# A graph attention layer on one core: the weights' DMA queue, the row squares, the maximum and the order of mask and low half are rearranged

## The chip, the core and the metric

The kernel runs on one core of a Trainium2 chip. A core has five engines with instruction streams of their own, which wait for each other by semaphores: TensorE (PE in the profile; PEld is its weight load), VectorE (DVE), ScalarE (ACT), GpSimd (POOL) and SyncE (SP). Sixteen DMA engines move data between HBM and the on-chip memory SBUF; products of PE land in PSUM. The metric is the device time of one execution in microseconds, the median of several runs.

## The reference

Input `x` has 4096 rows of 128 numbers, `adj` is a 4096 x 4096 matrix of int32 that holds 0 or 1. Cut to what matters:

```python
h = maximum(layernorm(x), 0)
logx = logmap0(h)                       # a scale per row: arccosh of column 0 over the norm of the rest
Wx = logx[:, 1:] @ W_gcn
h_in = logmap0(proj(expmap0([0, Wx])))  # again a scale per row, from the norm of the row of Wx
hh = h_in @ W_att
e = hh @ a_att[:128] + (hh @ a_att[128:]).T
att = softmax(where(adj > 0, e, -9e15), axis=1)
emb = proj(elu(att @ hh))
x + expmap0(sigmoid(logmap0(emb)))
```

In a row of the softmax the first term of `e` is constant and cancels. So the kernel needs one weight per source row, `p = exp(t - max t + 60)` with `t` the second term, and then for every target row the sum of `p * h_in` over its neighbours, divided by the sum of `p`. Multiplying with `W_att` is left until after that sum.

## The kernel before, in words

**The head.** SP loads `x` in four groups of eight blocks (a block is 128 rows; line 257), then `W_att`, `a_att` and `W_gcn` (lines 261 to 265). DVE goes group by group: statistics (576), the mean (578, 580), and `z = max(x - mean, 0)` (583), which it signals in eight quarters of four blocks (`z_done`). PE transposes each quarter, ACT copies the transposed blocks out of PSUM (846), PE multiplies them with the weights, and ACT copies the product `H` (831). POOL squares `z` quarter by quarter (527), and DVE sums those squares (603). From the sums DVE and ACT work out the scale of every row in a long chain of small operations on 128 x 32 numbers (606 to 694): logarithms and exponentials on ACT, the rest on DVE, each waiting for the one before. Squares of the rows of `H` (634 on DVE for the quarters 4 to 7, 838 on ACT for 0 to 3) enter that chain at line 661. Then come `t`, its maximum and minimum over each partition (699, 700), their transposes on PE (980, 981), one maximum over both (704), a matmul that spreads the two results over all partitions (984), the exponent's shift (707), the test whether the range of `t` is too wide for this way of computing (709 to 713, the flag `wide`), `p` on ACT (899), its bf16 form `w_bf` (717) and the factor `f` (721).

**The main loop.** The adjacency comes from HBM in 64 tiles of 1 MB of int32, numbered 0 to 63, which POOL's DMAs turn into bf16 on the way (512 KB in SBUF; lines 514 and 517). There are 36 slots for them; the loads of a new tile wait until PE has finished the one that held the slot (549), and 14 of the slots hold the head's scratch at first, so that their loads wait for points of the head. POOL issues all loads in the order of their numbers. DVE masks every tile in place: entry > 0 becomes the weight of its source row (737). PE multiplies the tile with the rows of `H`, which are kept as a high and a low f16 half (999); ACT makes the high half (905), DVE the low one (747), both during the first 16 tiles.

**Chunks and tails.** The targets are cut into five chunks: three wide ones (0 to 2) of 16 tiles each (tiles 0 to 15, 16 to 31, 32 to 47) and two slim ones of 8 tiles (48 to 55, 56 to 63). When PE is through with a chunk, ACT copies the sums out (447), PE multiplies with `W_att` (496, tile `Z`), and DVE and ACT work through the tail of the chunk in nine stages (function `tail_vector`), which end in the result rows (335) and a store by SP (270). The tables `WIDE_STAGES` and `SLIM_STAGES` say after which mask of the next chunk DVE does which stage. For the tail of chunk 2, for instance, stage 0 (343) comes after the mask of tile 50, stage 1 (349, 353) after that of tile 51, stages 2 to 4 after tile 52. DVE executes its instructions strictly in the order in which they are written: a mask whose tile has not landed holds up the tail stage that is written behind it.

Of the kernel before, what the change touches and what calls it, by code (L numbers as in the profile page):

```python
# [25 lines left out]
N, D = 4096, 128  # L26
P = 128
NB = N // P
# [10 lines left out]
FREE = SLOTS - 14  # L39
UNITS = 2 * WIDE_N + SLIM_N  # L40
QB = HALF // P
QN = NB // QB
ACT_SQUARES = 4
HSUM_TILE = 1
# [40 lines left out]
def build(nc, x, adj_t, w_gcn, w_att, a2, out):  # L85
# [7 lines left out]
    with ExitStack() as ctx:  # L93
# [160 lines left out]
        def _(eng):  # L254
# [247 lines left out]
        def _(eng):  # L502
# [31 lines left out]

            eng.wait_ge(tp_done, QN)
# [16 lines left out]
        def _(eng):  # L554
# [68 lines left out]
            settle()  # L623
            mul(c["zq"][:, :], c["zq"][:, :], c["rstd"][:, :])
# [13 lines left out]
            for u in range(ACT_SQUARES, QN - 2):  # L638
                square_H(u)
# [10 lines left out]
            for u in range(QN - 2, QN):  # L650
                square_H(u)
# [6 lines left out]
            settle()  # L658

            eng.wait_ge(sqH_done, QN)  # L660
            mul(c["n2"][:, :], c["r"][:, :], c["wq"][:, :])
            settle()
            mul(c["n2"][:, :], c["n2"][:, :], c["r"][:, :])
# [40 lines left out]
            eng.tensor_reduce(out=gmm[:, :], in_=misc[0:1, 0:2 * P].rearrange("o (a p) -> o a p", a=2),  # L704
                              axis=AX.X, op=ALU.max).then_inc(gmm_done, 1)
# [3 lines left out]
            step(eng.tensor_copy(spread[:, :], misc[:, 257:258]))  # L709
            settle()  # L710
            step(eng.tensor_tensor(spread[:, :], misc[:, 256:257], spread[:, :], op=ALU.add))
            settle()
            eng.tensor_scalar(out=wide[:, :], in0=spread[:, :], scalar1=RANGE_LIMIT, scalar2=None,
                              op0=ALU.is_gt).then_inc(wide_done, 1)
# [8 lines left out]
            settle()  # L723

            def mask_tile(tile, source_blocks):

                s = tile % SLOTS
                if tile < TILES - 1:
                    eng.wait_ge(raw_in[s], 16 * (tile // SLOTS + 1))
                if len(source_blocks) == 2:  # L730
                    parts = [(slice(0, 2), j, b) for j, b in enumerate(source_blocks)]
                else:
                    parts = [(i // 2, i % 2, b) for i, b in enumerate(source_blocks)]
                for h, j, b in parts:
                    if tile == TILES - 1:
                        eng.wait_ge(last_in[h], 16)
                    ins = eng.tensor_scalar(out=rawv[:, s, h, j, :], in0=rawv[:, s, h, j, :],  # L737
                                            scalar1=0.0, scalar2=w_bf[:, b:b + 1], op0=ALU.is_gt, op1=ALU.mult)
                    if tile == TILES - 1:
                        ins.then_inc(last_masked, 1)  # L740
                if tile < TILES - 1:
# [75 lines left out]
        def _(eng):  # L817
# [23 lines left out]
            U = QN  # L841
            eng.preload_act_table_set("natural_log_exp_and_others")
# [14 lines left out]
            copy_w(wgT[:, :], misc[:, P:2 * P], wT_mm, 2, wT_copied)  # L857
            copy_zT(0)
            copy_w(wg[:, 0:1], misc[:, 1:2], v_mm, 2, v_copied)
            copy_zT(1)  # L860
            copy_zT(2)
            for u in range(U):
                if u + 3 < U:
                    copy_zT(u + 3)
                copy_H(u)
                if u == U - 3:
                    eng.wait_ge(variance_ready, 1)
                    step(eng.activation(c["lv"][:, :], c["ve"][:, :], ACT.Ln), "ln_ve")
                    own("ln_ve")
                    step(eng.activation(c["r0"][:, :], c["lv"][:, :], ACT.Exp, scale=-0.5), "rstd0")  # L870
            for u in range(ACT_SQUARES - 1):
                square_H(u)
# [4 lines left out]
            square_H(ACT_SQUARES - 1)  # L877
            eng.wait_ge(acosh1_ready, 1)
            step(eng.activation(c["acosh1"][:, :], c["w"][:, :], ACT.Ln, bias=1.0), "acosh1")
            eng.wait_ge(n2_ready, 1)  # L880
# [57 lines left out]
        def _(eng):  # L938
# [39 lines left out]

            eng.wait_ge(tmm_done, 2)
            nc.tensor.transpose(misc[0:1, 0:P], tmm[:, 0:1], ident[:, :])  # L980
            nc.tensor.transpose(misc[0:1, P:2 * P], tmm[:, 1:2], ident[:, :]).then_inc(tmmT_done, 1)
            eng.wait_ge(gmm_done, 1)
            eng.wait_ge(const_done, 3)
            nc.tensor.matmul(misc[:, 256:258], ones_row[:, :], gmm[:, :], start=True, stop=True).then_inc(gmm_all, 1)
            eng.wait_ge(wide_done, 1)
# [18 lines left out]
            for m in range(WIDE_N):  # L1004
                if m >= 2:
                    eng.wait_ge(tail_act, (m - 2) * NA + A["acc1"])
                for k in range(WT):
                    tile(m * WT + k, (2 * k, 2 * k + 1), [acc[:, m % 2, 0, :], acc[:, m % 2, 1, :]])
                    if m == 1 and k == HSUM_TILE:
                        eng.wait_ge(hsum_done, 1)  # L1010
# [77 lines left out]
```

## Time and profile before

| what | value |
|---|---|
| runs | 196.77 us median of 3 (194.39 to 196.84) |
| profiled execution, its own time | 196.67 us |
| its span from first to last instruction | 194.6 us |
| busy: PE, DVE, ACT, POOL | 137.3, 150.5, 94.5, 49.5 us |
| granted TensorE clock, mean | 0.906 |
| read from HBM, written | 69.34 MB, 2.10 MB |

Times within the trace count from the start of the span. Between span and the execution's own time lie 2.1 us that the trace does not cover. A share of busy time says little on what sets the end, since this kernel has stages with different limits; for that one reads which wait ends last.

### The profile page before, as it was taken

What the parts mean: (1) busy time and instruction counts of PE and PEld (TensorE: products, weight loads), DVE (VectorE), ACT (ScalarE), POOL (GpSimd) and SP (SyncE); (2) the same over time, 40 slices, a digit from 0 to 9 for tenths busy, and PEclk for the clock granted to TensorE, in tenths of its full rate; (3) what the DMA queues carried; (4) which work ended last, traced back from release to release, by engine and by line L of the source; (5) the groups of instructions that cost most, each with busy time, mean ns of one, the idle gap of its engine ahead of it and who ended that gap; (6) DMA issues with size and microseconds to landing.
All of it is one profiled execution on the core that took longest, in us unless ns stands there. A gap on an engine that the chain in (4) does not pass through costs nothing.

```text
span 194.6 us, 2453 instructions
## 1 busy us (share of the span) xinstructions
PE 137.3 (71%) x672; PEld 72.3 (37%) x684; DVE 150.5 (77%) x578; ACT 94.5 (49%) x328; POOL 49.5 (25%) x85
## 2 busy tenths in 40 slices
PE   0076780011999999999999999999993738898000
PEld 0075680001344444464444644444641315344000
DVE  0999999966999999449879597369487593987763
ACT  2035579248999000156850576710456930665480
POOL 2899940922132354813340000000000000000000
PEclk9999997555699999999999999999999996999755
DMA  5999999999999999999999999999999999910101
GB/s 170 333 215 212 211 216 214 215 214 212 212 215 215 213 216 211 215 213 213 214 213 214 264 215 210 215 214 216 258 216 214 215 213 243 219 21 2 57 2 57
DMA packets 11263, 38.07 MB, mean 196 GB/s; under 512 B 1518, under 2 KB 1902, under 8 KB 11246
## 3 DMA queue, kind: packets, MB, share of 16 engines
q0 software_dynamic: 9360, 33.56, 86.0%
q1 hardware_dynamic: 1886, 4.33, 6.4%
q8 instruction: 6, 0.10, 0.2%
q14 instruction: 11, 0.09, 0.1%
HBM read 69.34 MB, written 2.10 MB: 367 GB/s over the span
## 4 chain that ended last, share of the span: by engine, by line
PE 55%; DVE 30%; ACT 8%; issue 2%; DMA 2%; another core or an unknown queue 0%; DVEq 0%; ACTq 0%
PE acc L999 50%; DVE raw L583 6%; PE Z L496 4%; DVE raw L576 3%; DVE raw L737 3%; DVE y L353 2%; DVE raw L603 2%; DMA xs<-in_x_dram 2%; DVE raw L569 2%; DVE raw L634 2%; DVE xs L335 2%; ACT L482 1%; ACT E L455 1%; ACT y L474 1%; DVE E L349 1%
## 5 line engine op out<-in xcount | busy, mean ns | idle before, releaser
L999 PE MATMUL acc<-raw,split 128*128 128x512 bf16 x500 | 114.3, 386 | 13.3 <-DVE raw L737 12.6
L999 PEld LDWEIGHTS acc<-raw,split 128*128 128x128 f16 x512 | 50.3, 99 | 74.6 <-issue 11.2
L737 DVE TENSOR_SCALAR raw<-raw,w_bf 128x1024 bf16<-128x1024 bf16 (+1 forms) x160 | 58.7, 427 | 7.7 <-DMA raw<-in_adj_t_dram 7.7
L514 POOL DMA_DIRECT2D raw<-in_adj_t_dram x63 | 39.2, 630 | 50.4 <-PE acc L999 32.7
L455 ACT ACTIVATE E<-y 128x127 f32<-128x127 f32 x44 | 13.1, 298 | 6.6 <-DVE y L353 6.5
L451 ACT ACTIVATE E<-Z,s_rden 128x128 f32<-128x128 f32 x32 | 8.8, 379 | 11.6 <-DVE s_rden L343 11.6
L447 ACT ACTIVATE accS<-acc,faint 128x512 f32<-128x512 f32 (+1 forms) x10 | 5.5, 600 | 16.4 <-PE acc L999 16.4
L343 DVE RECIPROCAL s_rden<-Z 128x4 f32<-128x4 f32 (+1 forms) x10 | 1.8, 178 | 12.6 <-PE Z L496 12.6
L583 DVE TENSOR_SCALAR raw<-xs,raw 128x128 f32<-128x128 f32 x32 | 11.4, 438 | 0.1
L905 ACT ACTIVATE split<-H,c_f 128x128 f16<-128x128 f32 x32 | 10.7, 395 | 0.9 <-DVE c_f L721 0.9
L892 ACT ACTIVATE H<-H,c_gr 128x127 f32<-128x127 f32 x32 | 10.7, 392 | 0.5 <-DVE c_gr L694 0.5
L980 PE MATMUL misc<-ident,raw 128*1 128x128 f32 x1 | 0.4, 373 | 14.4 <-DVE raw L700 14.4
L576 DVE BATCH_NORM_STATS2 raw<-xs 128x6 f32<-128x128 f32 x32 | 6.5, 274 | 5.1 <-DMA xs<-in_x_dram 5.1
L747 DVE SCALAR_TENSOR_TENSOR split<-H,c_f,split 128x128 f16<-128x128 f32 x32 | 9.8, 347 | 0.8 <-ACT split L905 0.8
L353 DVE SCALAR_TENSOR_TENSOR y<-Z,s_rden,E 128x128 f32<-128x128 f32 x32 | 9.2, 346 | 0.4
L912 ACT ACTIVATE faint<-misc 128x1 f32<-128x1 f32 x1 | 0.2, 173 | 19.1 <-PE misc L1011 19.1
L496 PEld LDWEIGHTS Z<-wa,accS 128*128 128x128 f32 x64 | 8.4, 203 | 1.9 <-ACT accS L447 1.1
L496 PE MATMUL Z<-wa,accS 128*128 128x128 f32 x64 | 8.5, 286 | 0.6 <-ACT accS L447 0.6
L335 DVE SCALAR_TENSOR_TENSOR xs<-y,s_F,xs 128x127 f32<-128x127 f32 x32 | 8.8, 347 | 0.0
L474 ACT ACTIVATE y<-y,s_f 128x128 f32<-128x128 f32 x28 | 8.7, 391 | 0.0
L527 POOL TENSOR_TENSOR raw<-raw 128x512 f32<-128x512 f32 x8 | 8.5, 1057 | 0.4 <-DVE raw L583 0.4
L455 ACT ACTIVATION_READ_ACCUMULATOR E<-y 128x1 f32 x44 | 8.3, 188 | 0.0
(132 smaller groups left out, 135.6 us busy)
## 6 DMA issues: line engine op xcount, KB each, us to landing
raw<-in_adj_t_dram POOLq DMA_DIRECT2D x63, 512.0 KB, 49.2
xs<-in_x_dram SPq DMA_DIRECT2D x4, 512.0 KB, 5.7
out_dram<-xs SPq DMA_DIRECT2D x3, 512.0 KB, 7.9
raw<-in_adj_t_dram POOLq DMA_DIRECT2D x2, 256.0 KB, 71.0
out_dram<-xs SPq DMA_DIRECT2D x1, 256.0 KB, 2.0
out_dram<-xs SPq DMA_DIRECT2D x2, 128.0 KB, 2.1
wa<-in_w_att_dram SPq DMA_DIRECT2D x1, 64.0 KB, 6.5
raw<-in_w_gcn_dram SPq DMA_DIRECT2D x1, 55.6 KB, 5.2
```

Of the source, the lines that this page charges most:

```text
L335: ins = eng.scalar_tensor_tensor(out=rows[:, b, 1:D], in0=sig[:, b, 1:D], scalar=s["F"][:, b:b + 1], in1=rows[:, b, 1:D], op0=ALU.mult, op ...
L353: ins = eng.scalar_tensor_tensor(out=y[:, b, :], in0=Z_block(n, b), scalar=s["rden"][:, b:b + 1], in1=E[:, b, :], op0=ALU.mult, op1=ALU.max)
L455: ins = eng.activation(sq[:, b, 1:D], source[:, b, 1:D], ACT.Square, accum_out=s[sums][:, b:b + 1])
L474: ins = eng.activation(sig[:, b, :], y[:, b, :], ACT.Sigmoid, scale=s["f"][:, b:b + 1])
L496: last = nc.tensor.matmul(Z_block(n, b), accS[:, b * P:(b + 1) * P], wa[:, :], start=(b == blocks[0]), stop=(b == blocks[-1]))
L514: eng.dma_start(raw[:, s, :], adj_t[tile]).then_inc(raw_in[s], 16)
L576: step(eng.bn_stats(stats[:, b, :], xs[:, b, :]))
L583: ins = eng.tensor_scalar(out=z[:, b, :], in0=xs[:, b, :], scalar1=c["mean"][:, b:b + 1], scalar2=0.0, op0=ALU.subtract, op1=ALU.max)
L737: ins = eng.tensor_scalar(out=rawv[:, s, h, j, :], in0=rawv[:, s, h, j, :], scalar1=0.0, scalar2=w_bf[:, b:b + 1], op0=ALU.is_gt, op1=ALU. ...
L892: ins = eng.activation(H[:, b, 1:D], H[:, b, 1:D], ACT.Copy, scale=c["gr"][:, b:b + 1])
L905: ins = eng.activation(hi[:, b, :], H[:, b, :], ACT.Copy, scale=c["f"][:, b:b + 1])
L999: ins = nc.tensor.matmul(banks[h], part[:, b, :], m, start=(part is hi and b == 0), stop=(part is lo and b == NB - 1))
```

## The change

Five things are rearranged; no size of a tile, a slot or a chunk changes.

- The four DMAs of the weights are issued by ScalarE at the start of its stream and no longer by SyncE behind the loads of `x`.
- The squares of `z` leave POOL. ACT computes those of the first five quarters (function `square_z`) with their sums, between its copies; DVE computes the other twelve blocks (new line 591), and its four reductions are gone. POOL issues its first 22 loads without squares between them; behind the sixth it sets up `wa`.
- DVE's squares of `H` stand at three places rather than two, the last with eight blocks behind a product `r * r` that now comes ahead of them; ACT's come one quarter ahead of each logarithm and two behind the last.
- Only the maximum goes through PE and DVE at once; the minimum follows behind it, and the test of the range stands behind the second tile's low half (function `flag`).
- In the first 16 tiles, the mask is written ahead of the low half, not behind it.

```diff
+ACT_Z_SQUARES = 5
...
             for g in range(XG):
                 load_x(g)
-            eng.dma_start(wa[:, :], w_att).then_inc(att_in, 16)
-            eng.dma_start(a2s[:, :], a2).then_inc(att_in, 16)
-            eng.wait_ge(zero_done, 1)
-            eng.dma_start(wg[1:WG_SPLIT + 1, 1:P], w_gcn[0:WG_SPLIT]).then_inc(gcn_in, 16)
-            eng.dma_start(wg[WG_SPLIT + 1:P, 1:P], w_gcn[WG_SPLIT:]).then_inc(gcn_in, 16)
...
-            for u in range(QN):
-                B = slice(u * QB, (u + 1) * QB)
-                for tile in range(FIRST_LOADS + 2 * u, min(FIRST_LOADS + 2 * u + 2, FREE)):
-                    load(tile)
-                eng.wait_ge(z_done, u + 1)
-                eng.tensor_tensor(sqz[:, B, :], z[:, B, :], z[:, B, :], op=ALU.mult).then_inc(sqz_done, 1)
...
+            for tile in range(FIRST_LOADS, FREE):
+                load(tile)
             eng.wait_ge(tp_done, QN)
             eng.wait_ge(roots_ready, 1)
...
+            eng.wait_ge(wide_done, 1)
             for tile in range(FREE + 12, SLOTS):
...
-            for g in range(XG):
-                G = slice(g * GB, (g + 1) * GB)
-                eng.wait_ge(sqz_done, 2 * g + 2)
-                step(eng.tensor_reduce(out=c["zq"][:, G], in_=sqz[:, G, 1:D], axis=AX.X, op=ALU.add))
+            for b in range(ACT_Z_SQUARES * QB, NB):
+                step(eng.scalar_tensor_tensor(out=sqz[:, b, 1:D], in0=z[:, b, 1:D], scalar=1.0, in1=z[:, b, 1:D],
+                                              op0=ALU.mult, op1=ALU.mult, accum_out=c["zq"][:, b:b + 1]))
...
+            mul(c["n2"][:, :], c["r"][:, :], c["r"][:, :])
+            for u in range(ACT_SQUARES + 2, QN):
+                square_H(u)
+            settle()
...
-            eng.tensor_reduce(out=gmm[:, :], in_=misc[0:1, 0:2 * P].rearrange("o (a p) -> o a p", a=2),
-                              axis=AX.X, op=ALU.max).then_inc(gmm_done, 1)
+            eng.tensor_reduce(out=gmm[:, 0:1], in_=misc[0:1, 0:P], axis=AX.X, op=ALU.max).then_inc(gmm_done, 1)
...
             for k in range(WT):
+                mask_tile(k, (2 * k, 2 * k + 1), signal=False)
+                if k == 0:
+                    eng.wait_ge(f_ready, 1)
                 eng.wait_ge(hi_done, k + 1)
                 for b in (2 * k, 2 * k + 1):
-                    eng.scalar_tensor_tensor(out=lo[:, b, :], in0=H[:, b, :], scalar=c["f"][:, b:b + 1],
-                                             in1=hi[:, b, :], op0=ALU.mult, op1=ALU.subtract)
-                mask_tile(k, (2 * k, 2 * k + 1))
+                    ins = eng.scalar_tensor_tensor(out=lo[:, b, :], in0=H[:, b, :], scalar=c["f"][:, b:b + 1],
+                                                   in1=hi[:, b, :], op0=ALU.mult, op1=ALU.subtract)
+                ins.then_inc(masked, 1)
+                if k == 1:
+                    flag()
...
+            def square_z(u):
+                eng.wait_ge(z_done, u + 1)
+                for b in range(u * QB, (u + 1) * QB):
+                    ins = eng.activation(sqz[:, b, 1:D], z[:, b, 1:D], ACT.Square, accum_out=c["zq"][:, b:b + 1])
+                ins.then_inc(sqz_done, 1)
```

How the instructions stand, DVE at the start of the main loop, before (`c_f` is `f`; `split` holds both halves of `H`; a wait stands in brackets):

```order
L717 TENSOR_SCALAR w_bf<-c_p 128x32 [waits prep_act]
L719 RECIPROCAL raw<-w_bf 128x32 [waits prep_dve]
L721 SCALAR_TENSOR_TENSOR c_f<-c_p,raw 128x32 [waits prep_dve]
L747 SCALAR_TENSOR_TENSOR split<-H,c_f,split 128x128 [waits hi_done,f_ready]
L747 SCALAR_TENSOR_TENSOR split<-H,c_f,split 128x128
L737 TENSOR_SCALAR raw<-raw,w_bf 128x2x512 [waits raw_in0]
L737 TENSOR_SCALAR raw<-raw,w_bf 128x2x512
```

and the same place of the changed kernel:

```order
L702 TENSOR_SCALAR w_bf<-c_p 128x32 [waits prep_act]
L704 RECIPROCAL raw<-w_bf 128x32 [waits prep_dve]
L706 SCALAR_TENSOR_TENSOR c_f<-c_p,raw 128x32 [waits prep_dve]
L730 TENSOR_SCALAR raw<-raw,w_bf 128x2x512 [waits raw_in0]
L730 TENSOR_SCALAR raw<-raw,w_bf 128x2x512
L743 SCALAR_TENSOR_TENSOR split<-H,c_f,split 128x128 [waits hi_done,f_ready]
L743 SCALAR_TENSOR_TENSOR split<-H,c_f,split 128x128
```

The wait for the high half, which ACT makes from `f`, now stands behind the mask and no longer ahead of it.

ACT at the start of its stream in the changed kernel (`raw` is scratch in the slots of later tiles; line 855 copies weights, 861 squares `z`, 849 copies transposed blocks); before, the stream began with the table load:

```order
L840 DMA wa<-in_w_att_dram 128x128
L841 DMA raw<-in_a_dram 128x1
L843 DMA raw<-in_w_gcn_dram 112x127 [waits zero_done]
L844 DMA raw<-in_w_gcn_dram 15x127
L845 ACT_TABLE_LOAD
L855 ACTIVATE raw<-misc 128x128 [waits wT_mm]
L855 ACTIVATE raw<-misc 128x1 [waits v_mm]
L855 ACTIVATE raw<-misc 128x128 [waits wT_mm]
L861 ACTIVATE raw<-raw 128x127 [waits z_done]
L861 ACTIVATE raw<-raw 128x127 x3
```

The four DMAs stand ahead of everything else that ACT does, and its first squares ahead of the first copies of transposed blocks.

## Rows read from the trace of the kernel before

**Rows 1.** The page, part 2: mean busy share of the DMA engines, 40 slices.
```profile
DMA  5999999999999999999999999999999999910101
```
**Rows 2.** Stretches: PE, PEld, DVE, ACT, POOL busy, granted clock, DMA share, GB/s.
```profile
3.00:4.00 1.00, 0.00 (x0) 0.00 (x0) 0.00 (x0) 0.00 (x0) 0.00 (x0) 1.00 0.71 225
...
10.00:20.00 10.00, 7.37 (x42) 6.36 (x42) 9.79 (x36) 4.41 (x11) 9.81 (x14) 1.00 1.06 213
...
170.00:180.00 10.00, 9.32 (x47) 4.52 (x46) 8.20 (x43) 6.33 (x18) 0.00 (x0) 1.00 0.08 15
```
**Rows 3.** Waits: who for whom, us in total, times, longest us.
```profile
PE acc L999 <- DVE raw L737: 12.6, 6, 4.2
...
DVE raw L737 <- DMA raw<-in_adj_t_dram: 7.7, 8, 1.6
```
**Rows 4.** Timeline of DVE from 118 us: start, us, line, what, [idle before].
```profile
120.79 0.88 DVE L737 TENSOR_SCALAR raw<-raw,w_bf 128x1024 bf16<-128x1024 bf16 x2 [0.96 <-DMA raw<-in_adj_t_dram]
...
130.62 0.88 DVE L737 TENSOR_SCALAR raw<-raw,w_bf 128x1024 bf16<-128x1024 bf16 x2 [0.83 <-DMA raw<-in_adj_t_dram]
...
132.13 2.18 DVE L335 SCALAR_TENSOR_TENSOR xs<-y,s_F,xs 128x127 f32<-128x127 f32 x8
...
135.56 1.14 DVE L737 TENSOR_SCALAR raw<-raw,w_bf 128x512 bf16<-128x512 bf16 x4 [0.19 <-DMA raw<-in_adj_t_dram]
138.00 1.14 DVE L737 TENSOR_SCALAR raw<-raw,w_bf 128x512 bf16<-128x512 bf16 x4 [1.30 <-DMA raw<-in_adj_t_dram]
...
141.82 1.14 DVE L737 TENSOR_SCALAR raw<-raw,w_bf 128x512 bf16<-128x512 bf16 x4 [0.85 <-DMA raw<-in_adj_t_dram]
```
**Rows 5.** Chain that ended last, 138 to 142 us: start, us, what.
```profile
138.96 1.80 PE Z L496 x16
...
140.79 0.18 DVE s_rden L343
140.97 0.82 another core or an unknown queue
```
**Rows 6.** The same chain in the head, 0 to 49 us.
```profile
0.77 4.30 DMA xs<-in_x_dram
...
24.68 1.47 DVE raw L569
...
26.58 4.47 DVE raw L603 x4
...
33.17 1.68 DVE raw L634 x16
...
43.55 0.23 PE misc L981
43.80 0.42 DVE gmm L704
...
47.70 0.81 DVE raw L737 x2
48.50 0.51 issue
49.02 1.06 PE acc L999 x2
```
**Rows 7.** Timeline of DVE, 11 to 20 us.
```profile
11.71 3.64 DVE L583 TENSOR_SCALAR raw<-xs,raw 128x128 f32<-128x128 f32 x8
...
17.46 2.56 DVE L583 TENSOR_SCALAR raw<-xs,raw 128x128 f32<-128x128 f32 x8
```
**Rows 8.** Timeline of ACT: a square of `H`, and the copy of chunk 2.
```profile
29.31 0.30 ACT L838 ACTIVATE raw<-H 128x127 f32<-128x127 f32 x1
...
137.34 1.27 ACT L447 ACTIVATE accS<-acc,faint 128x512 f32<-128x512 f32 x2 [7.53 <-PE acc L999]
```
**Rows 9.** DMA issues by line: engine, count, KB each, median us from issue to landing.
```profile
raw<-in_adj_t_dram POOLq DMA_DIRECT2D x63, 512.0 KB, 49.2
...
wa<-in_w_att_dram SPq DMA_DIRECT2D x1, 64.0 KB, 6.5
```

More of the change, by code:

```diff
@@ L623, in _ @@
             settle()
+            eng.wait_ge(sqz_done, ACT_Z_SQUARES)
             mul(c["zq"][:, :], c["zq"][:, :], c["rstd"][:, :])
@@ L636, in square_H @@
                 ins.then_inc(sqH_done, 1)
-            for u in range(ACT_SQUARES, QN - 2):
-                square_H(u)
+            square_H(ACT_SQUARES)
             eng.wait_ge(prep_act, PA["pair"])
@@ L649, in _ @@
             step(eng.reciprocal(c["rn"][:, :], pair_r[:, 1, :]))
-            for u in range(QN - 2, QN):
-                square_H(u)
+            square_H(ACT_SQUARES + 1)
             eng.wait_ge(prep_act, PA["acosh1"])
@@ L708, in _ @@
                                    op0=ALU.mult, op1=ALU.add), shift_ready)
[L709 to L714, printed above, removed]
+            eng.wait_ge(tmmT_done, 2)
+            eng.tensor_reduce(out=gmm[:, 1:2], in_=spare[0:1, 0:P], axis=AX.X, op=ALU.max).then_inc(gmm_done, 1)
             eng.wait_ge(prep_act, PA["p"])
@@ L722, in _, with flag, mask_tile @@
                                           op0=ALU.mult, op1=ALU.mult), f_ready)
-            settle()
-            def mask_tile(tile, source_blocks):
+            def flag():
+                eng.wait_ge(gmm_all, 2)
+                step(eng.tensor_copy(spread[:, :], misc[:, 257:258]))
+                settle()
+                step(eng.tensor_tensor(spread[:, :], misc[:, 256:257], spread[:, :], op=ALU.add))
+                settle()
+                eng.tensor_scalar(out=wide[:, :], in0=spread[:, :], scalar1=RANGE_LIMIT, scalar2=None,
+                                  op0=ALU.is_gt).then_inc(wide_done, 1)
+            def mask_tile(tile, source_blocks, signal=True):
                 s = tile % SLOTS
@@ L841, in _ @@
             U = QN
+            eng.dma_start(wa[:, :], w_att).then_inc(att_in, 16)
+            eng.dma_start(a2s[:, :], a2).then_inc(att_in, 16)
+            eng.wait_ge(zero_done, 1)
+            eng.dma_start(wg[1:WG_SPLIT + 1, 1:P], w_gcn[0:WG_SPLIT]).then_inc(gcn_in, 16)
+            eng.dma_start(wg[WG_SPLIT + 1:P, 1:P], w_gcn[WG_SPLIT:]).then_inc(gcn_in, 16)
             eng.preload_act_table_set("natural_log_exp_and_others")
@@ L857, in _ @@
             copy_w(wgT[:, :], misc[:, P:2 * P], wT_mm, 2, wT_copied)
+            square_z(0)
+            copy_w(wg[:, 0:1], misc[:, 1:2], v_mm, 2, v_copied)
             copy_zT(0)
-            copy_w(wg[:, 0:1], misc[:, 1:2], v_mm, 2, v_copied)
             copy_zT(1)
+            square_z(1)
             copy_zT(2)
[L862 to L872, printed above, removed]
+            copy_zT(3)
+            copy_H(0)
+            copy_H(1)
+            square_z(2)
+            copy_zT(4)
+            copy_H(2)
+            copy_zT(5)
+            copy_H(3)
+            square_z(3)
+            copy_zT(6)
+            copy_H(4)
+            copy_zT(7)
+            copy_H(5)
+            eng.wait_ge(variance_ready, 1)
+            step(eng.activation(c["lv"][:, :], c["ve"][:, :], ACT.Ln), "ln_ve")
+            own("ln_ve")
+            step(eng.activation(c["r0"][:, :], c["lv"][:, :], ACT.Exp, scale=-0.5), "rstd0")
+            square_z(4)
+            copy_H(6)
+            copy_H(7)
+            square_H(0)
             eng.wait_ge(roots_ready, 1)
@@ L876, in _ @@
             step(eng.activation(pair_e[:, :, :], pair_e[:, :, :], ACT.Exp, scale=0.5), "pair")
-            square_H(ACT_SQUARES - 1)
+            square_H(1)
             eng.wait_ge(acosh1_ready, 1)
             step(eng.activation(c["acosh1"][:, :], c["w"][:, :], ACT.Ln, bias=1.0), "acosh1")
+            for u in range(2, ACT_SQUARES):
+                square_H(u)
             eng.wait_ge(n2_ready, 1)
@@ L976, in _ @@
                     transpose_z(u + 4)
+            eng.wait_ge(tmm_done, 1)
+            nc.tensor.transpose(misc[0:1, 0:P], tmm[:, 0:1], ident[:, :]).then_inc(tmmT_done, 1)
             eng.wait_ge(tmm_done, 2)
-            nc.tensor.transpose(misc[0:1, 0:P], tmm[:, 0:1], ident[:, :])
-            nc.tensor.transpose(misc[0:1, P:2 * P], tmm[:, 1:2], ident[:, :]).then_inc(tmmT_done, 1)
-            eng.wait_ge(gmm_done, 1)
+            nc.tensor.transpose(spare[0:1, 0:P], tmm[:, 1:2], ident[:, :]).then_inc(tmmT_done, 1)
             eng.wait_ge(const_done, 3)
-            nc.tensor.matmul(misc[:, 256:258], ones_row[:, :], gmm[:, :], start=True, stop=True).then_inc(gmm_all, 1)
-            eng.wait_ge(wide_done, 1)
+            for i in range(2):
+                eng.wait_ge(gmm_done, i + 1)
+                nc.tensor.matmul(misc[:, 256 + i:257 + i], ones_row[:, :], gmm[:, i:i + 1],
+                                 start=True, stop=True).then_inc(gmm_all, 1)
             def tile(tile_no, source_blocks, banks):
```

7 lines of the change are left out of this document (3 added, 4 removed).

## The prediction, made before the changed kernel ran

> **What bounds the kernel now.** I read the slices of the span first, since the shares of busy time mix a head, a main loop and tails. The DMA engines are full from the second slice to the thirty-fifth [rows 1]: 1.06 of their time at 213 GB/s in the head already, and down to 0.08 only past 170 us [rows 2]. The adjacency is a stream without a break. A tile lands a median 49.2 us after its issue [rows 9], so some twenty tiles are always queued, and when POOL issues a load does not matter, as long as the queue is not empty.
>
> Next come the waits: PE waits 12.6 us for masks, DVE 7.7 us for tiles, in eight pieces [rows 3]. Which of them reaches the end? The timeline of DVE shows where the stream has caught up with the work: masks wait for tile 43 at 120.79 and for tile 47 at 130.62 [rows 4], which is (130.62 - 120.79) / 4 = 2.46 us a tile. The last of the eight waits is tile 51, at 141.82 [rows 4]. It comes 3.82 us behind tile 50 (138.00), 1.36 us more than a period, because the store of chunk 1, 512 KB, was let go at 132.13 + 2.18 = 134.3 and shares the engines.
>
> The chain of waits confirms it: PE's products with `W_att` (138.96), the reciprocal on DVE (140.79), then 0.82 us of "unknown queue" [rows 5], which are the 0.85 us that DVE waits for tile 51 [rows 4]. Behind that mask stand stages 1 to 8 of chunk 2, and then everything else to the end, and DVE waits for no tile any more. So the end is the landing of tile 51 plus the work behind it: 194.6 - 141.82 = 52.8 us, none of which the change touches. What lies ahead of 141.82 counts only if it moves that landing.
>
> **The change part by part.** The head runs on DVE's chain, so I price it there, and then ask what covers it.
>
> *Squares of z.* Two pieces of DVE were stretched while POOL squared: the second group of `z` took 3.64 us against 2.56 of the third [rows 7], and one small product 1.47 us [rows 6]. Without POOL's squares the first gives 1.08; the second gives between 0 and 1.47, and I take 1.2, since it is an operation on 128 x 32 numbers. The four reductions cost 4.47 us [rows 6]; twelve blocks on DVE instead, at 1.68 / 8 = 0.21 us a block [rows 6] (the sixteen instructions are eight squares and their read-outs), cost 2.52. Gain 1.95. ACT takes twenty blocks of at most 0.30 [rows 8], 6.0 us, which it can place while it waits for DVE: it is busy 4.41 us of the ten from 10 to 20 [rows 2]. If that cover fails, these 6 us come back on the head, no further.
>
> *Squares of H.* DVE still does sixteen blocks; what they hide changes, not their sum. I count nothing (bounds: none, or the 0.2 us of one product).
>
> *Maximum alone.* The second transpose, 0.23, leaves the path; the reduction over half as many numbers gives 0 to half of 0.42 [rows 6]. I take 0.1, together 0.3. The test of the range, three operations on one number a partition, moves into the loop behind tile 1; at the 0.18 of a small reciprocal [rows 5] each I count 0.5 us of DVE, which PE does not notice if it is then working on tiles 0 and 1.
>
> *Mask ahead of the low half.* The first mask, 0.81 [rows 6], now runs while ACT makes the high half: 0.8 gained, once.
>
> *Weights through ScalarE.* The issue moves to the front of ACT's stream, past nothing that is urgent there. What it may cost `x` is a rival below; for the head I count 0, bounds a loss of 2.2 us and a gain of 0.3 us (the DMA share was 0.71 between 3 and 4 us [rows 2], which more packets could fill).
>
> Sum for the head: 1.1 + 1.2 + 1.95 + 0.3 + 0.8 = 5.4 us. PE's first product with a tile moves from 49.0 [rows 6] to about 43.7.
>
> *What covers it.* PE has tile 47 done at 137.34 [rows 8], 6.7 us behind its landing. With the lead, PE gets no nearer than one mask (0.88) and its own tile. Products with `W_att`, the reciprocals and ACT's exponentials follow earlier by one to three us; the mask of tile 50 at 138.00 and its 1.14 us [rows 4] stand ahead of the reciprocals anyway. DVE is then free at 139.2 or so, not at 140.97, and waits for tile 51: about 2.5 us where it waited 0.85. The lead turns into waiting for DMA, and the time stays.
>
> *Does the landing itself move?* The bytes ahead of tile 51 are the same: `x`, weights, 52 tiles, the stores of chunks 0 and 1. The store of chunk 0 comes some 5 us earlier, still ahead of it; the store of chunk 1 hangs on tile 47, so it stays. The engines were full, so only the gap of the first us can be won (0.3), and only a gap that is opened can be lost.
>
> POOL's issue is moved past its squares, so loads 7 to 22 come earlier, and loads 34 and 35 wait for the range test in addition, at about 46 us with twenty tiles queued. Both cost nothing as long as the queue holds.
>
> So the span stays 194.6, less perhaps 0.2. The profiled execution took 196.67, close to the median of the runs, 196.77. I say **196.5 us**.
>
> **Rivals.**
>
> *Part of the lead gets through* (faster). If the 0.82 us of the chain were something else than tile 51, the path would run through the reciprocal and move by 0.85 plus 140.79 - 139.2, so 2.4 us: 194.3. For it: the chain does not name the queue, and one of the three runs before was at 194.39, which nothing here explains. Against it: the timeline names the DMA, and the waits ahead of it fall on the 2.46 us grid. Chance 0.16.
>
> *The whole lead gets through* (faster). It would take landings 5.4 us earlier, so a stream that is held up by the head rather than by its engines: 191.3. A share of 1.06 in every stretch speaks against it. Chance 0.06.
>
> *The weights delay x* (slower). The first group of `x` lands 4.30 us after its issue, the weights took 6.5 us from theirs [rows 6, 9]. Issued at the same time as `x`, their small packets share the engines; if the first group came only with the weights, it would be 6.5 - 4.3 = 2.2 us late. POOL's first load waits for this group, so the stream would start late, and here nothing covers it: 196.7 + 2.2 = 198.9. It decides from the point where the engines run dry between the last group of `x` and the first tile; as long as `x` is queued, a late start costs nothing, since the same bytes pass in another order. Chance 0.12, of which 0.03 that it passes 2% (a delay of 4 us).
>
> The Trainium skill, "DMA: Bandwidth & Descriptors", section "Queues, rings and completion order", gives each issuing engine a queue row of its own, between which every DMA engine goes round packet by packet. By that rule the weights would overtake three groups of `x`, and the first group would be later by part of the weights. No run here shows two such queues beside each other yet.
>
> *The head does not shorten*, because ACT becomes its bound with 6 us of squares more. Up to 6.7 us less one tile's work are covered by the same stream, so the time is the forecast's; this is part of its chance.
>
> **How the numbers follow.** Forecast (196.5, within 0.7 either way) 0.66, part of the lead 0.16, the whole lead 0.06, late `x` 0.12. The range takes in the forecast, the partial lead and most of the late `x`: 194.0 to 198.7. It leaves out the whole lead and the worst of the delay. Two per cent, 3.9 us, is about what a measurement here can tell from no change: faster by more only with the whole lead, 0.06; slower by more only with the long delay, 0.03; within, 0.91.
>
> **What the profile after would show.** If I am right: PE's first tile product at 43 to 45 us; DVE's squares of `z` 2.5 us where the reductions were 4.5; DVE's waits for tiles up from 7.7 us to 11 or more, in a dozen pieces or so, starting well before tile 43; PE's wait for masks up by some us; the mask of tile 51 at 141.5 to 142.2 with 2 to 3 us of waiting ahead of it; 52.8 us from there to the end. I am wrong if the mask of tile 51 starts more than 1 us away from 141.82, or if it does not wait for a tile, or if the work behind it no longer takes 52.8 us. If the first group of `x` lands past 6 us and tile 51 is late by as much, the rival with the weights holds.

## The result, and the profile after

The changed kernel took 197.44 us (median of 20 runs, 195.79 to 198.58); the kernel before took 196.54 beside it (20 runs, 194.39 to 198.25). The medians differ by 0.9 us; the ratio is 1.007, 95% interval 1.0043 to 1.0098: a small loss, within 2%. The ratios in this document leave out runs over 1.5% above the fastest of their kernel, here six of the 20 before and none of the changed kernel, so 1.007 stands somewhat above the ratio of the medians of all runs, 1.0046. The range of the prediction held the time, but the forecast was no change, and the interval leaves no change out. Both kernels' runs scatter by 3 to 4 us, in part with the granted clock: the four shortest spans of the changed kernel (192.6 to 192.8 us) had a mean of 0.913 to 0.930, the seven longest (195.1 to 195.4) 0.899 to 0.901, though the lowest, 0.888, belongs to three in between. So the differences below are read from medians, or row by row from traces.

The loss is hardly inside the trace. The span of the changed kernel has a median of 194.4 us; that of the kernel before has medians of 194.0 to 194.3 in the three sets, 87 runs, that stand beside the experiments. What is left between the span and the time of the execution is 3.0 us (2.78 to 3.29 in 20 runs); before, it is 2.0 (1.96 to 2.17 in those 87), so the two do not overlap. The profiled execution of the changed kernel took 196.78 us with a span of 193.9, so 2.9 outside; the one before had 2.1.

Inside, the page's DMA row shows the same full stream as [rows 1]:

```profile
DMA  5999999999999999999999999999999999920101
```

The waits (who for whom, us in total, times, longest), which answer to [rows 3]:

```profile
DVE raw L730 <- DMA raw<-in_adj_t_dram: 14.5, 13, 2.5
...
PE acc L1024 <- DVE raw L730: 11.2, 8, 3.6
```

DVE's waits for tiles went from 7.7 us in 8 pieces to 14.5 in 13. The chain of the head, which answers to [rows 6] (start, us, what), ends 6.1 us earlier, 42.94 for 49.02:

```profile
0.76 4.53 DMA xs<-in_x_dram
...
40.95 0.79 DVE raw L730 x2
41.80 0.62 DVE split L743 x2
42.42 0.52 issue
42.94 13.01 PE acc L1024 x49
```

The timeline of DVE, which answers to [rows 4] (start, us, line, what, idle time before), shows the stream caught up with from 105 us on:

```profile
105.27 0.88 DVE L730 TENSOR_SCALAR raw<-raw,w_bf 128x1024 bf16<-128x1024 bf16 x2 [2.50 <-DMA raw<-in_adj_t_dram]
...
120.31 0.88 DVE L730 TENSOR_SCALAR raw<-raw,w_bf 128x1024 bf16<-128x1024 bf16 x2 [1.50 <-DMA raw<-in_adj_t_dram]
...
130.13 0.88 DVE L730 TENSOR_SCALAR raw<-raw,w_bf 128x1024 bf16<-128x1024 bf16 x2 [0.82 <-DMA raw<-in_adj_t_dram]
...
137.51 1.14 DVE L730 TENSOR_SCALAR raw<-raw,w_bf 128x512 bf16<-128x512 bf16 x4 [1.30 <-DMA raw<-in_adj_t_dram]
139.13 0.18 DVE L339 RECIPROCAL s_rden<-Z 128x4 f32<-128x4 f32 x1 [0.48 <-PE Z L492]
140.37 0.18 DVE L339 RECIPROCAL s_rden<-Z 128x4 f32<-128x4 f32 x1 [1.05 <-PE Z L492]
141.33 1.14 DVE L730 TENSOR_SCALAR raw<-raw,w_bf 128x512 bf16<-128x512 bf16 x4 [0.78 <-DMA raw<-in_adj_t_dram]
```

Tiles 43, 47, 50 and 51 start their masks 0.48, 0.49, 0.49 and 0.49 us earlier than in [rows 4]: of 6.1 us of lead, half a microsecond is left at tile 51, where the prediction allowed the landing 0.3. From there to the end it is 193.9 - 141.33 = 52.6 us (52.8 before).

What does differ at the end is the DMA traffic behind the last store. The view of DMA from 193 to 200 us, first of the kernel before, then of the changed one, has the rate in 40 slices of 0.175 us and the row of the queue that brings instructions (packets, MB, share of 16 engines):

```profile
GB/s 88 12 12 0 0 0 0 0 0 0 0 47 0 0 0 0 0 0 0 0 0 0 0 0 0 0 0 0 0 0 0 0 0 0 0 0 0 0 0 0
...
q14 instruction: 1, 0.01, 0.3%
```

```profile
GB/s 0 0 0 0 0 0 47 0 0 0 0 0 0 0 0 0 0 0 0 0 47 0 0 0 0 0 0 0 0 0 0 0 0 0 0 0 0 0 0 0
...
q14 instruction: 2, 0.02, 0.7%
```

Each 47 is one packet of 8 KB on that queue, a piece of code. Behind the last store there is one before, at about 195.0 us, and two in the changed kernel, at about 194.1 and 196.6, the second 2.7 us past the end of the span. The experiments ask whether that is where the 0.9 us are.

### The profile page after: what moved, and what is told of

Same layout as the page of the kernel before. It is cut to its first block, busy times and chain, and to the rows that moved or that the text cites. A ratio compares the mean times of both kernels' runs of the same rounds, so it can differ in the third digit from the quotient of the medians.

```text
span 193.9 us, 2512 instructions
## 1 busy us (share of the span) xinstructions
PE 142.1 (73%) x674; PEld 75.5 (39%) x686; DVE 143.3 (74%) x599; ACT 98.6 (51%) x368; POOL 42.5 (22%) x77
## 4 chain that ended last, share of the span: by engine, by line
DVE 36%; PE 32%; ACT 18%; another core or an unknown queue 7%; issue 3%; DMA 2%; DVEq 0%; ACTq 0%
PE acc L1024 25%; DVE raw L730 11%; DVE y L349 5%; DVE xs L331 4%; PE Z L492 3%; ACT y L470 3%; DMA xs<-in_x_dram 2%; ACT L478 2%; ACT E L451 2%; ACT H L829 2%; ACT raw L861 2%; DVE raw L566 2%; DVE E L345 2%; PE acc L979 1%
## 5 line engine op out<-in xcount | busy, mean ns | idle before, releaser
L1024 PE MATMUL acc<-raw,split 128*128 128x512 bf16 x500 | 116.0, 388 | 14.6 <-DVE raw L730 11.2
L730 DVE TENSOR_SCALAR raw<-raw,w_bf 128x1024 bf16<-128x1024 bf16 (+1 forms) x160 | 59.0, 426 | 14.5 <-DMA raw<-in_adj_t_dram 14.5
L510 POOL DMA_DIRECT2D raw<-in_adj_t_dram x63 | 40.1, 669 | 52.4 <-PE acc L1024 27.9
L492 PEld LDWEIGHTS Z<-wa,accS 128*128 128x128 f32 x64 | 9.2, 219 | 2.1 <-ACT accS L443 1.1
L492 PE MATMUL Z<-wa,accS 128*128 128x128 f32 x64 | 9.3, 302 | 0.6 <-ACT accS L443 0.6
L1003 PE MATMUL misc<-ident,raw 128*1 128x128 f32 x1 | 0.4, 373 | 12.6 <-DVE raw L689 12.6
L321 DVE SCALAR_TENSOR_TENSOR E<-y 128x127 f32<-128x127 f32 x20 | 4.7, 287 | 3.7 <-ACT y L470 3.0
L979 PE MATMUL acc<-raw,split 128*128 128x128 f32 x48 | 7.3, 306 | 0.1
(135 smaller groups left out, 142.2 us busy)
```

Source lines behind the costliest of these rows:

```text
L492: last = nc.tensor.matmul(Z_block(n, b), accS[:, b * P:(b + 1) * P], wa[:, :], start=(b == blocks[0]), stop=(b == blocks[-1]))
L510: eng.dma_start(raw[:, s, :], adj_t[tile]).then_inc(raw_in[s], 16)
L1024: ins = nc.tensor.matmul(banks[h], part[:, b, :], m, start=(part is hi and b == 0), stop=(part is lo and b == NB - 1))
```

## The experiments

Each ran beside the kernel before on the same chip (the e and g runs on one chip, the f runs on another). "Outside" is the median of the execution's time less its span; median and span are those of the runs in the ratio, which the column "runs" counts, and the last column has the median of all runs. The kernel before beside the e, f and g runs has medians of 196.14, 196.28 and 195.59 us in the ratio (27 of 35, 27 of 35, 16 of 17 runs) and 196.27, 196.39 and 195.97 over all.

| kernel | edit | median | span | outside | ratio to before, 95% | runs | median of all |
|---|---|---|---|---|---|---|---|
| changed | | 197.44 | 194.4 | 3.00 | 1.007 (1.0043 to 1.0098) | 20 of 20 | 197.44 |
| e1 | changed, weights on SyncE again | 197.32 | 194.3 | 3.09 | 1.0068 (1.003 to 1.0106) | 12 of 12 | 197.32 |
| e2 | before, weights on ScalarE | 195.53 | 193.7 | 1.80 | 0.9987 (0.9928 to 1.0046) | 6 of 12 | 197.51 |
| e3 | before, `a_att` alone on ScalarE | 196.88 | 195.0 | 1.84 | 1.0069 (1.0028 to 1.0111) | 11 of 12 | 196.96 |
| e4 | e1, stage 1 ahead of tile 51 | 195.36 | 192.2 | 3.07 | 0.9968 (0.992 to 1.0016) | 10 of 12 | 195.68 |
| f1 | before, DVE's stream longer by 22 | 197.33 | 194.25 | 3.08 | 1.0069 (1.0024 to 1.0115) | 12 of 12 | 197.33 |
| f2 | changed, DVE's stream longer by 40 | 195.93 | 194.1 | 1.81 | 1.0014 (0.997 to 1.0057) | 12 of 12 | 195.93 |
| f3 | e4, DVE's stream longer by 40 | 195.14 | 193.1 | 2.02 | 0.9952 (0.9902 to 1.0003) | 9 of 12 | 195.59 |
| f4 | before, stage 1 ahead of tile 51 | 194.77 | 192.7 | 2.06 | 0.9937 (0.9889 to 0.9985) | 6 of 13 | 197.36 |
| g1 | f3, half the result rows later | 193.48 | 191.45 | 2.03 | 0.9896 (0.9849 to 0.9942) | 6 of 6 | 193.48 |
| g2 | f4, half the result rows later | 193.38 | 191.4 | 2.02 | 0.9897 (0.9844 to 0.9951) | 6 of 6 | 193.38 |
| g3 | f2, store of chunk 1 held back | 195.11 | 193.2 | 1.83 | 0.9963 (0.9927 to 0.9999) | 12 of 12 | 195.11 |
| g4 | g1, store of chunk 1 held back | 193.63 | 191.55 | 2.05 | 0.9886 (0.9845 to 0.9927) | 6 of 6 | 193.63 |

**First theory (A in the expectations): another issuing engine costs time at the end of the program.** The change makes ScalarE issue DMAs, which it never did before. e1 takes that back, e2 adds it alone, e3 adds the smallest piece of it.

e1:
```diff
             for g in range(XG):
                 load_x(g)
+            eng.dma_start(wa[:, :], w_att).then_inc(att_in, 16)
...
             U = QN
-            eng.dma_start(wa[:, :], w_att).then_inc(att_in, 16)
...
```

> The changed kernel with its weights issued by SyncE behind the loads of x again; the rest of the change stays. Theory A (the loss lies outside the span: a second engine that issues DMAs in hardware costs about 0.9 us of every execution): outside the span 2.0 to 2.2 us instead of 2.9 to 3.0, span 194.2, time 196.4, a tie with the kernel before within 0.2%. Theory B (the loss lies in the main loop, where PE now starves and its clock falls): time stays at 197.4, outside the span as in the kernel before.

Outside stayed at 3.09 us with no DMA of ScalarE left. Theory A falls; theory B has the time right and the place wrong, since it wanted outside as in the kernel before. The mask of tile 51 is at 141.48 in its trace, after a wait of 2.42.

e2 makes the same move the other way in the kernel before:
```diff
-            eng.dma_start(wa[:, :], w_att).then_inc(att_in, 16)
...
             U = QN
+            eng.dma_start(wa[:, :], w_att).then_inc(att_in, 16)
...
```

> The kernel before with only the four weight DMAs moved to ScalarE. Theory A: outside the span 2.9 to 3.0 us, span 194.5, time 197.4, ratio 1.005. Theory B: time as before, 196.5, outside the span 2.1 us.

Outside is 1.80, so the move adds nothing there. In its trace the first group of `x` reaches DVE at 5.41 us.

e3:
```diff
-            eng.dma_start(a2s[:, :], a2).then_inc(att_in, 16)
...
             U = QN
+            eng.dma_start(a2s[:, :], a2).then_inc(att_in, 16)
```

> The kernel before with only the load of a_att (0.5 KB, the smallest of the four) issued by ScalarE. If Theory A holds by queue (one DMA is enough): outside the span 2.9 to 3.0 us, time 197.4. If it goes by bytes or packets: outside the span 2.1 to 2.4 us, time 196.5 to 196.8. Theory B: 196.5.

Outside is 1.84, so nothing is added again. All five kernels with a weight DMA on ScalarE even have 0.1 to 0.2 us less outside than those of the same code length without one (1.80 and 1.84 against 2.02 to 2.06; 1.81 and 1.83 against 2.02 to 2.05; 3.00 against 3.07 to 3.09); why, no run shows. The 0.7% of e3 lie in the span (195.0). In e2, which moves more, the span is 193.7 in the six runs of the ratio and 195.65 over all twelve. Whether such DMAs lengthen the span of the kernel before stays open; between the changed kernel and e1 they do not (194.4 and 194.3).

**The gate.** The prediction says that stage 1 of chunk 2 waits behind a mask that waits for tile 51. e4 writes that stage ahead of the mask (on top of e1):
```diff
-    {2: [0], 3: [1], 4: [2, 3, 4], 6: [5], 7: [6, 7, 8]},
+    {2: [0, 1], 4: [2, 3, 4], 6: [5], 7: [6, 7, 8]},
```

> The first kernel of this call (weights back on SyncE) with stage 1 of the tail of chunk 2 written behind the mask of tile 50 and no longer behind that of tile 51. If the landing of tile 51 is the gate of the end: DVE does stage 1 while the tile is still under way, the mask of tile 51 starts near 143 without a wait, stage 2 starts near 145.3 instead of 146.8, and the time falls by 1.0 to 1.5 us against the first kernel, to 195.1. If the gate is elsewhere (the tail's own chain on ACT or PE): no change, 196.4.

The span fell by 2.1 us against e1, the median by 2.0 (1.7 and 1.6 over all runs), with outside at 3.07 as in e1. DVE's timeline of e1, where the mask of tile 51 waits ahead of stage 1, and the start of stage 2 (363):

```profile
141.48 1.14 DVE L735 TENSOR_SCALAR raw<-raw,w_bf 128x512 bf16<-128x512 bf16 x4 [2.42 <-DMA raw<-in_adj_t_dram]
...
146.96 0.17 DVE L363 TENSOR_SCALAR sp<-s_q 128x8 f32<-128x8 f32 x1 [0.29 <-ACT E L456]
```

In e4 the products of stage 1 come first, and both masks behind them find their tiles there:

```profile
141.35 1.12 DVE L354 SCALAR_TENSOR_TENSOR y<-Z,s_rden,E 128x128 f32<-128x128 f32 x4
...
142.85 1.13 DVE L354 SCALAR_TENSOR_TENSOR y<-Z,s_rden,E 128x128 f32<-128x128 f32 x4
143.89 2.18 DVE L735 TENSOR_SCALAR raw<-raw,w_bf 128x512 bf16<-128x512 bf16 x8
145.99 0.17 DVE L363 TENSOR_SCALAR sp<-s_q 128x8 f32<-128x8 f32 x1
```

So tile 51 was the gate that the prediction named. Between these two traces stage 2 comes 0.97 us earlier, and the span is shorter by the same (193.3 for 194.2); f3 against f2, the same line in another pair, gives 1.0 in the medians of the span. The gate is worth about 1 us, and the rest of the 2.1 lies within the scatter of the runs.

**Second theory (C in the expectations): the length of VectorE's code.** What e1 has in common with the changed kernel, and e2 and e3 with the kernel before, is, among what else the change rearranges, the code of VectorE. Compiled, its stream is 992 instruction words before and in e2, e3, and 1014 in the changed kernel, e1 and e4. The stream ends in the branch for a wide range of `t`, which is skipped. f1 puts 22 instructions into that branch of the kernel before, where they never execute; f2 puts 40 into that of the changed kernel (1054 words).

f1 (f2 and f3 the same with `range(40)`):
```diff
             with eng.If(go == 1):
                 eng.nop().then_inc(g_free, 1)
+                for _ in range(22):
+                    eng.nop().then_inc(pad, 1)
```

> The kernel before, with 22 instructions added to VectorE's stream inside the branch for a too wide range, which is never taken: nothing more is executed, the stream only becomes as long as in the changed kernel. Theory C (the loss is code loading: the end of a longer stream costs one more serial load of instructions after the last store): outside the span 3.0 us and not 2.0, two instruction packets behind the last store and not one, span unchanged, time 0.9 us above the kernel before. Rivals: it is another stream (ScalarE's, TensorE's), or the executed work itself; then outside the span 2.0 and no change.

> The changed kernel as it is, with 40 such instructions added to VectorE's stream in the branch that is never taken. Theory C, if what costs is where the end of the stream falls and not how long it is: the end moves on past the place where a further load begins, so one packet behind the last store again, outside the span 2.0 us, time 196.4, a tie with the kernel before. If mere length costs: outside stays 3.0, time 197.4 or more. If another stream is the cause: 3.0, 197.4.

> The kernel with stage 1 written behind the mask of tile 50, with the same 40 instructions that are never executed. Theory C by place: outside 2.0 us, time 194.7, faster than the kernel before by 0.8%. Otherwise 195.7 as without them.

Instructions that never run moved the time: the kernel before went from 2.04 us outside to 3.08 and reproduced the whole loss (1.0069 against 1.007), and the changed kernel went from 3.00 to 1.81 and lost its loss. f3 brought e4 from 3.07 to 2.02; its time came out at 195.14 and not 194.7, since its span is 193.1 where e4 has 192.2, with nothing that runs changed: so far do two sets of runs of the same work differ. The same DMA row, from 193 us to the end, of f1 and of f2:

```profile
q14 instruction: 2, 0.02, 0.9%
```

```profile
q14 instruction: 1, 0.01, 0.3%
```

The second code packet comes and goes with the extra microsecond here, in e1 and e4 too (two packets, 3.09 and 3.07); in these four it lands 2.7 us past the end of the span. But g4, further down, has a second packet as well. Its view from 188 to 200 us, 0.3 us a slice, where each 27 is one packet:

```profile
GB/s 0 27 3 304 167 307 106 10 3 0 0 0 27 0 0 0 0 0 27 0 0 0 0 0 0 0 0 0 0 0 0 0 0 0 0 0 0 0 0 0
```

The last two lie behind its last store, the second 1.9 us past the end of the span, and this run has 2.0 us outside. So a second packet alone does not cost the microsecond. That VectorE's code decides is shown: apart from the semaphore that the added words name, which f1 and f2 have alike, nothing else differs between the kernel before and f1, or the changed kernel and f2. It is not that longer is slower, since 1054 words cost less than 1014. That the engine waits for a packet at the end is argued from when the packets come, not shown; no row says whose code they bring. The three lengths tell two levels, not where the step between them lies.

**What the lead is worth without the gate.** f4 is e4's line in the kernel before:

> The kernel before with only stage 1 of the tail of chunk 2 moved behind the mask of tile 50. Without the shorter head the reciprocals wait for PE until 140.8, so stage 1 cannot be through before 144.3, and stage 2 comes at about 146.5 instead of 147.3: 0.6 to 0.9 us gained, 195.6. If the lead of the head is worth nothing even with the gate lifted, it gains as much as the version with the shorter head did over its own parent (1.6 us): 194.7.

It came out as fast as f3, but on 6 of 13 runs only; over all runs f3 has 195.59 and f4 197.36, and its one trace is of a run of 198.15. Alone it settles nothing. The next pair asks again, with one more gate moved: PE idles 3.56 us in f3 ahead of tile 56, whose mask stands behind the result rows of chunk 2. g1 writes stage 8, the second half of those rows, behind that mask; g2 does the same in f4.

```diff
-    {2: [0, 1], 4: [2, 3, 4], 6: [5], 7: [6, 7, 8]},
+    {2: [0, 1], 4: [2, 3, 4], 6: [5], 7: [6, 7]},
...
+                    if i == 1 and k == 0:
+                        tail_vector(eng, [8], WIDE_B, (WIDE_N - 1) * WIDE_B, WIDE_N - 1)
```

> The changed kernel with its stage 1 of chunk 2 ahead of tile 51 and with 40 unexecuted instructions on VectorE (f3), and in addition the result rows of chunk 2 (2.18 us on VectorE) behind the mask of tile 56 and no longer ahead of it. Theory that the masks behind the result rows bound PE: the mask of tile 56 starts about 2.2 us earlier or waits for its tile, PE's idle time ahead of tile 56 falls from 3.56 us to about 2.5, and the span falls by 0.5 to 1 us against f3, to about 192.3; outside the span 1.8 to 2.1 us; median 194.5 to 195.2. Rival that the end hangs on the last tiles' landing or on work behind the chunk 2 store: the span stays within 0.3 us of f3, median about 195.5.

> The kernel before with stage 1 ahead of tile 51 and the result rows of chunk 2 behind the mask of tile 56, so g1 without the shortened head. If the lead of the head is worth nothing behind a saturated stream, it agrees with g1 within 0.4 us (median 194.5 to 195.2, outside the span 2.0). If the lead is worth something once the wait for tile 51 is out of the way, it is slower than g1 by 0.5 to 1.5 us.

g1 came out at 193.48 and g2 at 193.38: both about 1% faster than the kernel before (0.9896 and 0.9897), and the shortened head is worth nothing between them that six runs each can tell. PE's timelines of g1, then of g2, show where the lead ends (tile 56, the products `Z` of chunk 3):

```profile
157.76 0.59 PE L1029 MATMUL acc<-raw,split 128*128 128x512 bf16 x2 [2.52 <-DVE raw L736]
158.57 2.34 PE L1029 MATMUL acc<-raw,split 128*128 128x512 bf16 x5 [0.22 <-issue]
160.71 1.50 PE L498 MATMUL Z<-wa,accS 128*128 128x128 f32 x8
```

```profile
160.25 1.89 PE L1001 MATMUL acc<-raw,split 128*128 128x512 bf16 x7 [2.22 <-DVE raw L737]
161.97 1.05 PE L496 MATMUL Z<-wa,accS 128*128 128x128 f32 x8
```

And the stretch from 157.7 to 162.3 us of each (busy PE, PEld, DVE, ACT, POOL; then granted clock, DMA share, GB/s):

```profile
157.70:162.30 4.60, 4.32 (x17) 2.71 (x19) 2.24 (x10) 0.29 (x2) 0.00 (x0) 0.63 1.05 215
```

```profile
157.70:162.30 4.60, 2.32 (x12) 1.23 (x12) 4.49 (x18) 0.84 (x2) 0.00 (x0) 1.00 1.07 214
```

g1 starts tile 56 2.49 us ahead of g2, but gets it done on a clock of 0.63 and reaches `Z` 1.26 us ahead; the first reciprocal behind it is at 161.80 against 162.61, so 0.8 us are left in these two profiled runs and none in the medians. The idle time ahead of tile 56 is 2.52, as expected, though only 1.05 us of rows were moved, half of the 2.18 in the expectation. The mask of tile 56 starts 1.93 us earlier than in f3 (156.48 for 158.41); the other 0.9 us it had before the result rows already. The span fell by 1.65 us against f3 (on another chip), more than the 0.5 to 1 expected; what of that is the move and what a lower clock of f3, whose products from 134.86 us on took 3.35 us where g1 has 1.89, these runs don't separate.

**The store ahead of tile 51.** g3 holds the 512 KB of chunk 1's result back until the tail of chunk 2 is past its stage 1 (on f2); g4 does so on g1.

```diff
-            for c in range(WIDE_N):
-                store(c, c * WIDE_B, WIDE_B)
+            store(0, 0, WIDE_B)
+            eng.wait_ge(tail_dve, NV * 2 + V["y1"])
+            store(1, WIDE_B, WIDE_B)
+            store(2, 2 * WIDE_B, WIDE_B)
```

> The changed kernel with 40 unexecuted instructions (f2), and the store of chunk 1 held back until chunk 2 is through its first activation, behind tile 51. Theory that the 512 KB of this store, shared among the same DMA engines, are what makes tile 51 come 1.36 us late, and that the end hangs on tile 51: the mask of tile 51 starts at about 140.1 rather than 141.45, and the span falls by 1.2 to 1.4 us against f2, to about 192.9, median 194.6. Rival that something else bounds the end by then (the reciprocals or the clock of PE, or the last tiles, ahead of which the store still comes): mask earlier, but the span falls by less than 0.5.

> g1 with the store of chunk 1 held back as in g3. If both act on the same wait, g4 equals the faster of g1 and g3, about 194.5. If they add, 193.5 to 194. If neither acts, about 195.5 as f3.

DVE's timeline of f2, then of g3, at tile 51:

```profile
138.69 0.35 DVE L340 RECIPROCAL s_rden<-Z 128x4 f32<-128x4 f32 x2
141.45 1.14 DVE L731 TENSOR_SCALAR raw<-raw,w_bf 128x512 bf16<-128x512 bf16 x4 [2.41 <-DMA raw<-in_adj_t_dram]
```

```profile
139.61 0.18 DVE L342 RECIPROCAL s_rden<-Z 128x4 f32<-128x4 f32 x1 [0.86 <-PE Z L495]
140.51 0.18 DVE L342 RECIPROCAL s_rden<-Z 128x4 f32<-128x4 f32 x1 [0.71 <-PE Z L495]
140.61 1.11 DVE L733 TENSOR_SCALAR raw<-raw,w_bf 128x512 bf16<-128x512 bf16 x4
```

In g3 tile 51 is there when DVE comes to it, so the store was what made it late. The mask starts 0.84 us earlier and not 1.36, because now the reciprocals are the last thing it waits for, and in this run `Z` took PE 2.57 us at a lower clock (0.69 from 137 to 140.5 us; 1.95 us at 1.00 in f2). The span fell by 0.9 us, between what the two theories gave. g4 equals g1 within 0.2, as expected if both edits lift the same wait; the expectation's own band for adding, 193.5 to 194, holds it too, but g1 alone had come out that low. g1, g2 and g4 agree within 0.3 us and are the fastest versions here, 0.99 of the kernel before; g2 needs none of the change.

## Why the prediction was right and wrong

**The step that failed** is the last of the sum: "the span stays 194.6, less perhaps 0.2. The profiled execution took 196.67 ... I say 196.5 us". It takes the 2.07 us between span and execution for a constant. The span did stay (194.4 at the median), and the 2.07 became 3.0. I had counted every instruction that the change adds by what it takes to execute, and none by what it adds to the code; f1 shows that 22 more words at these lengths cost 1.04 us without one of them running. None of the four rivals had its place outside the span. With that term at 3.0 the forecast of the span gives 194.4 + 3.0 = 197.4, the measured time.

**The cover held.** Most signs named ahead came out: the first product at 42.94 (43 to 45 named, 0.06 us short), DVE's waits at 14.5 us in 13 pieces from 105 us on, tile 51 at 141.33 (141.5 to 142.2 named; 1 us from 141.82 would have been wrong), 52.6 us behind it. One did not: PE's wait for masks was to rise and fell, from 12.6 us in 6 pieces to 11.2 in 8. e4 and g3 lift the gate from its two sides. That the head's lead is worth nothing even behind a gate that is open rests on g1 against g2 alone.

**The terms of the head** were off in both directions. The timeline of DVE in the changed kernel:

```profile
11.07 1.66 DVE L573 TENSOR_SCALAR raw<-xs,raw 128x128 f32<-128x128 f32 x8
...
18.39 1.66 DVE L573 TENSOR_SCALAR raw<-xs,raw 128x128 f32<-128x128 f32 x8
...
20.33 0.19 DVE L559 TENSOR_TENSOR raw<-raw 128x32 f32<-128x32 f32 x1
...
25.02 0.42 DVE L559 TENSOR_TENSOR raw<-raw 128x32 f32<-128x32 f32 x2 [1.52 <-ACT raw L889]
...
28.75 0.55 DVE L630 RECIPROCAL raw<-raw 128x64 f32<-128x64 f32 x1 [0.67 <-ACT raw L897]
```

I took the 2.56 us of [rows 7] for a group of `z` that nothing disturbs and credited only the 3.64 with a gain of 1.08: this term of the sum was mis-sized. Every group now takes 1.66 to 1.69. So 2.56 was stretched as well, and DVE reaches the small product 24.68 - 20.33 = 4.35 us earlier, not 1.1. That product itself, 1.47 us in [rows 6], takes 0.19: 1.28 gained for 1.2 priced. Of the 32 subtractions before, five took 1.09 to 1.42 us each and the others 0.27 to 0.40; in the changed kernel none takes more than 0.41. The Trainium skill, "SBUF — State Buffer", section "Who interferes with whom", lets a two-port form of `tensor_scalar` and GpSimd shut each other out for a whole instruction; four of the five agree, since each overlaps a square of 1.04 to 1.06 us on POOL, but no row says which form ran. The fifth does not fit: it is in the first group and starts at 8.55 us, 1.2 us ahead of POOL's first square, while POOL issued loads; beside loads no subtraction of the changed kernel is stretched. Its cause stays open. The kernel before, DVE and POOL:

```profile
7.18 2.63 DVE L583 TENSOR_SCALAR raw<-xs,raw 128x128 f32<-128x128 f32 x8
...
5.36 4.40 POOL L514 DMA_DIRECT2D raw<-in_adj_t_dram  x8 [3.69 <-DMA xs<-in_x_dram]
9.75 1.08 POOL L527 TENSOR_TENSOR raw<-raw 128x512 f32<-128x512 f32 x1
```

The lesson is the baseline: no row of the kernel before showed the operation alone.

The squares of `z` on DVE run from 20.88 to 23.50, 2.62 us for the 2.52 priced. But ACT, whose squares I counted at nothing under the cover of its idle time, became what DVE waits for: 1.52 and 0.67 us. The two errors nearly cancel: 6.1 us for the 5.4 of the sum.

**The wait for tile 51** was forecast at about 2.5 us and is 0.78 in this trace. In e1 and f2, which differ from the changed kernel in nothing that touches this place, it is 2.42 and 2.41. The difference is PE. The stretch from 136.2 to 139.6 us of the kernel before, then of the changed one (columns as in [rows 2]):

```profile
136.20:139.60 3.40, 3.40 (x21) 2.06 (x20) 1.64 (x6) 1.27 (x2) 0.00 (x0) 1.00 1.04 247
```

```profile
136.20:139.60 3.40, 3.40 (x16) 2.89 (x14) 1.33 (x6) 0.25 (x1) 0.00 (x0) 0.51 1.05 264
```

The clock was granted at 0.51, near the lower of its levels (1.2 GHz), so the products `Z` took 3.15 us where f2 has 1.95, and the reciprocals came at 140.37. A PE that has caught up with the stream waits in pieces (0.33, 0.55 and 2.04 us ahead of tiles 46, 47 and 48), which it did not before. But f2 waited 0.50 and 2.05 there and g1 0.56 and 2.05, and neither lost its clock at this place; why one run does and another does not stays open. The products had room here, since tile 51 came later still.

**The weights' rival** had its direction right and its size wrong. `W_att` landed 4.7 us after its issue (6.5 in [rows 9]), the first group of `x` reached DVE at 5.32 us (5.08 before), 0.24 late and not 2.2, and the delay did not come back at tile 51. By the rule of the Trainium skill that the prediction quoted, from "DMA: Bandwidth & Descriptors", section "Queues, rings and completion order", the weights should overtake `x`. The trace agrees in part, at a tenth of the bound: `W_att`, issued at 0.8 us, landed at about 5.5, just behind the first group of `x` (5.29) and ahead of the last, which was issued at 2.1 and took 8.0.

The partial lead, with 0.16, did not come: in the changed kernel the chain still ends in the "unknown queue" of tile 51 (0.75 us ahead of 141.33). Its one argument, a run of the kernel before at 194.39, was scatter: that kernel's 20 runs reach from 194.39 to 198.25.

## What to carry to other kernels

Work that is taken out ahead of a saturated stream turns into waiting for the stream: find the transfer that is waited for last and either write what does not need it ahead of that wait, or take other traffic from in front of it. Either was worth about 1 us here; together with the later result rows the reordered tail came to 1% in a few lines, with 6 us off the head (g1) and without (g2) alike. And subtract the span from the execution's time for both kernels before looking for a difference inside: 22 words that never ran cost 1 us here, more than all the rest of this change.

## What the runs showed of the hardware that I had not expected

- The time outside the span depends on the length of one engine's code, and does not grow with it: 992 words of VectorE's stream 1.8 to 2.1 us (before, e2, e3, f4, g2), 1014 words 3.0 to 3.1 (changed, e1, e4, f1), 1054 words 1.8 to 2.1 (f2, f3, g1, g3, g4). In the four longer ones a second code packet lands 2.7 us past the span; the one of g4, 1.9 us past it, costs nothing.
- A group of eight subtractions with a maximum (128 x 128 each) on DVE takes 1.66 us with no squares on POOL, and 2.56 to 3.64 in the kernel whose POOL squares, where single instructions of the eight take 1.1 to 1.4 us instead of 0.3.
- A lead can be eaten by the clock: 2.49 us ahead at tile 56 became 0.8 some four microseconds later. PE had idled 2.52 us just before and worked on at 0.63 (g1), where g2, after 2.22 us, worked at 1.00; what decides between the two, the runs do not show.
